# Attention with experts on eight cores: x kept in DRAM as bf16 from pass 1 on, and reloaded through SyncE's queue

## Chip, cores, metric

One Trainium2 chip; the kernel runs on all 8 cores, each with its own half of one batch element's queries. Nothing is exchanged between cores. The metric is the device time of one execution, that of the slowest core.

## The reference, cut to what matters

x has 4 x 4096 x 2048 float32 elements, 16 heads of 128, 8 experts of rank 64.

```python
xq, xk, xv = x @ wq.T, x @ wk.T, x @ wv.T          # split into 16 heads of 128
scores = einsum('bqhd,bkhd->bhqk', xq, xk)
probs  = softmax(scores)
out    = einsum('bhqk,bkhd->bqhd', probs, xv)      # then joined over heads
x = layernorm(x + out @ wo.T)
# FFN: route each token to its best of 8 experts of rank 64
sel = B[e] @ (A[e] @ x) / 64 * max(softmax(x @ Wr.T + br))
x = layernorm(x + sel)
```

## The kernel before, in words

A core scores 2048 queries against 4096 keys. Its input x of the whole batch element, transposed, lies in DRAM as `xch`: 8 tiles t of 512 tokens, each 128 partitions x 8192 float32 (4 MB). On chip there is room for two such tiles as bf16, `XB[0]` and `XB[1]` (`big1`, 2 MB each), tile t going to `XB[t % 2]`.

The projections run in 16 passes hp, one for each head. A pass goes over the 8 tiles: K and V for every tile, Q for tiles 0 to 3 as well, the core's own queries. A job (K, Q or V of a tile) is 16 units of four matmuls (L359, 32 output columns each); behind each V stands a job T, one unit of 16 transposes (L384) for the V before it. That makes 20 jobs of 16 units and 8 of one unit, 328 units a pass. Pass 0 runs before anything else. Each later pass hp is spread over the 64 turns s in which head hp - 1 is scored, some five units a turn.

A turn s on TensorE: the scores of 32 queries with 4096 keys (L404, 8 matmuls, tile `psS`), small gathers and denominators of a group of four turns (`psX`), the projection units of the turn (`psP`), and a part of the values' product of an older group of 16 turns (`psO`, L359, 27 turns behind). VectorE takes the maximum (L678) and flips the probabilities (L699), ScalarE exponentiates (L572) and empties the projection banks (L559 to L564), GpSimd rescales the probabilities (L273) and does small operations on row statistics (L248, L255, L264). Each engine's order is written out by hand, turn by turn.

Reloading x: once V of tile t is projected, `XB[t % 2]` is free. `reload_after[s]` holds, for the turn s in which that happens, the next tile for this buffer (t + 2, or t - 6 of the next pass). In turn s + 1 GpSimd runs `reload` (L235): it waits for the semaphore sPJ of that V job and issues a DMA from `xch` (L239) that casts float32 to bf16, counted on sX[t % 2]. TensorE's job K of the tile waits for that count (L374, `x_count`). Before the reload of tile 2 GpSimd also issues the weights of the next head (`weights`, L222, 3 MB as float32, 1.5 MB as bf16). All of these are casts, on GpSimd's queue. In pass 0, lines 227 to 232 load x.

SyncE (SP) holds the queue of plain copies. In the heads' stage it has only the stores of attention outputs: `store(G)` (L325) waits until ScalarE has emptied group G of 16 turns into `ost[G % 2]` and writes 128 KB to `adram` (L327). ScalarE needs the same `ost` again two groups later. Afterwards SP loads the joined heads from `adram` (L333, 2 MB in rows of 1 KB) and stores y (L351, 1 MB in rows of 8 KB). Behind the last head come the output projection (`psD`, L450) and the experts.

Of the kernel before, what the change touches and what calls it, by code (L numbers as in the profile page):

```python
# [7 lines left out]
BF16 = mybir.dt.bfloat16  # L8
# [14 lines left out]
def dap(t, off, dims):  # L23
    return bass.AP(t, off, [list(d) for d in dims])

def build_nc():
    nc = bass.Bass("TRN2", target_bir_lowering=False)
# [13 lines left out]
    y = nc.dram_tensor("y", [NQ, D], F32, kind="ExternalOutput")  # L42

    adram = nc.dram_tensor("adram", [H, 128, NQ], BF16)

    from contextlib import ExitStack
    ctx = ExitStack()
# [7 lines left out]
    XB = [big1[:, i * 8192:(i + 1) * 8192] for i in range(2)]  # L55
# [51 lines left out]
    def sem(name):  # L107
        return e(nc.semaphore("s_" + name))

    sLd, sLdG = sem("ld"), sem("ldg")  # L110
    sW0, sW = sem("w0"), [sem("wa"), sem("wb")]
    sX = [sem("x0"), sem("x1")]
    sPJ, sPE = sem("proj"), sem("projev")
    sS, sM, sE = sem("score"), sem("max"), sem("exp")
    sSP, sGA, sLE, sBE = sem("spread"), sem("gathered"), sem("least"), sem("below")
# [15 lines left out]
    NSTEP = 64 * H  # L131
    NRB = 16 * H
    NG = 4 * H
    FLAG = 11
    PLAG = 10
    VLAG = FLAG + 16

    jobs, job_no, bank_of, prev_user = [], {}, [], []
    units = [[] for _ in range(H + 1)]

    def add_job(item, bank):
        p = len(jobs)
        prev_user.append(max([q for q in range(max(0, p - 6), p) if bank_of[q] == bank], default=-1))
        job_no[item] = p
        jobs.append(item)
        bank_of.append(bank)
        return p

    mm_jobs = 0
    for hp in range(H):  # L150
        for t in range(8):
            for kind in (("K", "Q", "V") if t < 4 else ("K", "V")):
# [3 lines left out]
                if kind == "V" and back[0] >= 0:  # L156
                    q = add_job(("T",) + back, 1 - bank)
                    p = add_job((kind, hp, t), bank)
                    units[hp] += [(p, k) for k in range(8)] + [(q, 0)] + [(p, k) for k in range(8, 16)]
                else:  # L160
                    p = add_job((kind, hp, t), bank)
# [44 lines left out]
    reload_after = {-1: [(1, 0), (1, 1)]}  # L206
    for s in range(NSTEP):
        for p in turn_jobs(s):
            kind, hp, t = jobs[p]
# [3 lines left out]
                reload_after.setdefault(s, []).append((hp + 1, t - 6))  # L213
    WO_TURN = NSTEP - 64 + 8

    def x_count(hp, t):
        return 16 * (4 * hp + t // 2 + 1)

    with nc.Block() as block:
        @block.gpsimd  # L220
        def _(eng):
            def weights(hp):  # L222
                eng.wait_ge(sPJ, job_no[("V", hp - 2, 7)] + 1)
                eng.dma_start(WB[hp % 2][:, :], wh.ap()[hp, :, :]).then_inc(sW[hp % 2], 16)
# [10 lines left out]
            def reload(hp, t):  # L235
                if hp + 1 < H and t == 2:
                    weights(hp + 1)
                eng.wait_ge(sPJ, job_no[("V", hp, t - 2) if t >= 2 else ("V", hp - 1, t + 6)] + 1)
                eng.dma_start(XB[t % 2][:, :], xch.ap()[t, :, :]).then_inc(sX[t % 2], 16)  # L239

            def spread_out(R):
# [39 lines left out]
            for s in range(NSTEP + PLAG):  # L281
                for hp, t in reload_after.get(s - 1, ()):
                    reload(hp, t)
                if s == WO_TURN:
                    eng.wait_ge(sPJ, len(jobs))
                    eng.wait_ge(sS, NSTEP - 64)
                    wo(0)
                    residual(0)
                    wo(1)
                    residual(1)  # L290
                    wo(2)
                    wo(3)
                R, c = s // 4, s % 4
                if c == 0 and 0 <= R - 1 < NRB:
                    spread_out(R - 1)
                if c == 2 and 0 <= R - 1 < NRB:
                    differences(R - 1)
                if c == 3 and 0 <= R - 1 < NRB:
                    products(R - 1)
                if s >= PLAG:  # L300
                    rescale(s - PLAG)
# [16 lines left out]
        @block.sync  # L318
        def _(eng):
            for i, (dst, src) in enumerate(((identb, identd), (brs, brb), (quad, quadd), (same_row_b, quadbd))):  # L320
                if i:
                    eng.wait_ge(sLd, 16 * i)
                eng.dma_start(dst[:, :], src.ap()[:, :]).then_inc(sLd, 16)

            def store(G):  # L325
                eng.wait_ge(sO, G + 1)
                eng.dma_start(adram.ap()[G // 4, :, (G % 4) * 512:(G % 4 + 1) * 512],  # L327
                              ost[G % 2][:, :]).then_inc(sOS[G % 2], 16)

            def outputs(g):  # L330
                G = NG - 4 + g
                eng.wait_ge(sOS[G % 2], 16 * (G // 2 + 1))
                eng.dma_start(AO[g].rearrange("p (h q) -> p h q", h=16),  # L333
                              dap(adram, g * 512, [[NQ, 128], [128 * NQ, 16], [1, 512]])).then_inc(sAO[g], 16)

            for G in range(NG - 3):
                store(G)
            eng.wait_ge(sAV, NG - 4)
            outputs(0)
            store(NG - 3)  # L340
            store(NG - 2)
            eng.wait_ge(sAV, NG - 1)
            outputs(1)
            outputs(2)
            store(NG - 1)
            eng.wait_ge(sOP, 16)
            outputs(3)

            for i in range(16):
                eng.wait_ge(sN2, i + 1)  # L350
                eng.dma_start(y.ap()[i * 128:(i + 1) * 128, :], obuf[i % 2]).then_inc(sOUT[i % 2], 16)  # L351
            for p in range(2):
                eng.wait_ge(sOUT[p], 16 * 8)

        @block.tensor
        def _(eng):
            def in_strips(out, lhsT, rhs, start, stop):
                for a in range(4):
                    mm = eng.matmul(out[32 * a:32 * a + 32, :], lhsT[:, 32 * a:32 * a + 32], rhs,  # L359
                                    start=start, stop=stop)  # L360
                return mm

            def project(p, k):
                kind, hp, t = jobs[p]
                bank = psP[:, bank_of[p] * 512:(bank_of[p] + 1) * 512]
                if k == 0:
                    if p == 0:
                        eng.wait_ge(sW0, 16)
                    if p == 1:
                        eng.wait_ge(sW[0], 16)  # L370
                    if hp >= 1 and (kind, t) == ("K", 0):
                        eng.wait_ge(sW[hp % 2], 16 * (hp // 2 + 1))
                    if kind == "K":
                        eng.wait_ge(sX[t % 2], x_count(hp, t))  # L374
                    if kind == "T":
                        if p == job_no[("T", 0, 0)]:
                            eng.wait_ge(sLd, 16)
                        eng.wait_ge(sPE, job_no[("V", hp, t)] + 1)
                    if prev_user[p] >= 0:
                        eng.wait_ge(sPE, prev_user[p] + 1)  # L380
                if kind == "T":
                    for j in range(4):
                        for a in range(4):
                            mm = eng.transpose(bank.bitcast(BF16)[32 * a:32 * a + 32, j * 128:(j + 1) * 128],  # L384
                                               VT[t % 2].rearrange("p (u k) -> p k u", k=4)[:, j, 32 * a:32 * a + 32],
                                               identb[:, :])
                    mm.then_inc(sPJ, 1)
                    return
                m = "KQV".index(kind)
                mm = in_strips(bank, WB[hp % 2][:, m * 2048 + k * 128:m * 2048 + (k + 1) * 128],  # L390
                                XB[t % 2][:, k * 512:(k + 1) * 512], start=(k == 0), stop=(k == 15))
                if k == 15:
                    mm.then_inc(sPJ, 1)
# [63 lines left out]
            for p, k in units[0]:  # L457
                project(p, k)
            for s in range(NSTEP + VLAG):
                if s < NSTEP:  # L460
                    scores(s)
                if s % 4 == 2 and 0 <= s // 4 - 1 < NRB:
                    gather(s // 4 - 1)
                if s % 4 == 0 and 0 <= s // 4 - 2 < NRB:
                    denominators(s // 4 - 2)
                if s < NSTEP:
                    for p, k in turn_units(s):
                        project(p, k)
                for q in range(ORATE * (s - OFIRST), min(ORATE * (s - OFIRST + 1), 16 * NIN)) if s >= OFIRST else ():
                    out_project(q // 16, q % 16)  # L470
                u = s - VLAG
                if u >= 0 and AV_FIRST[u % 16] < AV_FIRST[u % 16 + 1]:
                    values(u // 16, AV_FIRST[u % 16], AV_FIRST[u % 16 + 1])
# [361 lines left out]
def _get_nc():  # L835
    global _NC_CACHE
    if _NC_CACHE is None:
        _NC_CACHE = build_nc()
    return _NC_CACHE
# [48 lines left out]
```

## Time and profile before

| | us |
|---|---|
| median of 3 runs | 2988.09 (2976.74 to 2993.79) |
| the profiled execution, device time | 2989.42 |
| its span on the slowest core (core 0) | 2987.9 |
| busy in it: TensorE, VectorE, ScalarE, GpSimd | 2589.2, 2110.2, 1725.8, 1446.2 |

The profile is of one execution, on the core with the longest span. Times are from that span's start. "Busy" leaves out the issue of DMAs and waits for semaphores. The granted clock of TensorE is given as a share of 2.4 GHz: 1 is that level, 0.5 is 1.2 GHz, a value between them a mean over both. A wait "issue" is time of an engine in which nothing that it waited for is seen. A landing time is from a DMA's issue to its last byte, and the KB of an issue are those written. The DMA queue q0 is that of GpSimd's issues, q1 that of SP's, q8 carries the engines' instructions.

### The profile page before, as it was taken

Reading aid. Unit: us, or ns where it says so; the run is one execution under the profiler, and the core shown is the slowest. Engines: PE = TensorE matmul, PEld = TensorE weight load, DVE = VectorE, ACT = ScalarE, POOL = GpSimd, SP = SyncE. Lnnn points to the kernel's source line nnn. Section 1 sums busy time; section 2 is a strip of 40 time slices with the busy share of each in tenths; the row PEclk is TensorE's granted clock in tenths of the full one; section 3 lists DMA queues with packets and bytes.
Section 4 is the critical chain, followed back from the end, with each engine's and each line's share of the span. In section 5 each row is a group of like instructions: output and inputs, shape, how many; then the busy total and the mean of one; then the engine's idle time right before and its main releaser. Section 6 shows DMA issues by size and latency. Waiting matters only on the chain.

```text
span 2987.9 us, 108065 instructions; the slowest of 8 cores (2958.3 to 2987.9 us)
## 1 busy us (share of the span) xinstructions
PE 2589.2 (87%) x44096; PEld 1424.0 (48%) x44096; DVE 2110.2 (71%) x3136; ACT 1725.8 (58%) x3090; POOL 1446.2 (48%) x1964
## 2 busy tenths in 40 slices
PE   4678889889998898989898888989899896899996
PEld 2344545555454554545444454555455552344442
DVE  0067778777787887878778777878787789735544
ACT  1155666656665665656656565656666666536665
POOL 0045555555565565656556555656566557600000
PEclk9899999999999999999999999999999999999998
DMA  8976667676767676666666767667676557253221
GB/s 139 155 130 120 119 125 133 114 139 109 131 122 129 121 134 124 123 125 122 126 114 124 129 111 131 126 118 133 125 136 125 104 101 132 63 150 85 68 68 71
DMA packets 45033, 355.24 MB, mean 119 GB/s; under 512 B 4608, under 2 KB 21120, under 8 KB 23296
## 3 DMA queue, kind: packets, MB, share of 16 engines
q0 software_dynamic: 24192, 314.62, 58.3%
q1 hardware_dynamic: 20352, 33.70, 3.3%
q8 instruction: 356, 5.83, 0.8%
q14 instruction: 133, 1.09, 0.2%
HBM read 637.74 MB, written 25.17 MB: 222 GB/s over the span
## 4 chain that ended last, share of the span: by engine, by line
PE 61%; DMA 23%; issue 8%; DVE 3%; POOL 2%; ACT 2%; DVEq 0%; POOLq 0%; ACTq 0%
PE psP L359 27%; DMA big<-xch 23%; PE psO L359 12%; PE psS L404 10%; PE psD L450 8%; DVE row_stats L678 2%; PE psH L511 2%; PE psE L525 2%; POOL pb L273 1%; PE psP L384 1%; PE psX L359 1%; POOL big L273 1%; ACT big L572 1%; DVE big L699 0%; ACT big L564 0%
## 5 line engine op out<-in xcount | busy, mean ns | idle before, releaser
L678 DVE TENSOR_REDUCE row_stats<-psS 128x1 f32<-128x1024 f32 x1024 | 1249.4, 1220 | 663.2 <-PE psS L404 620.5
L359 PE MATMUL psP<-big 128*32 128x512 bf16 x20480 | 1403.7, 390 | 248.1 <-DMA big<-xch 192.3
L572 ACT ACTIVATE big<-psS,row_stats 128x1024 bf16<-128x1024 f32 x768 | 855.2, 1114 | 655.2 <-DVE row_stats L678 654.7
L359 PEld LDWEIGHTS psP<-big 128*32 128x32 bf16 x20480 | 632.1, 98 | 679.7 <-issue 340.8
L273 POOL TENSOR_SCALAR big<-big,row_stats,rden 128x1024 bf16<-128x1024 bf16 x768 | 913.4, 1193 | 2.7 <-issue 1.2
L404 PE MATMUL psS<-big 128*32 128x512 bf16 x8192 | 694.6, 387 | 64.5 <-ACT big L572 28.7
L359 PE MATMUL psO<-big 128*32 128x512 bf16 x8192 | 707.4, 402 | 15.7 <-issue 15.2
L699 DVE STREAM_TRANSPOSE big<-big 128x512 f32<-128x512 f32 x768 | 543.6, 708 | 1.5 <-POOL big L273 1.3
L255 POOL TENSOR_TENSOR row_stats<-least,row_stats 128x4 f32<-128x4 f32 x256 | 50.9, 199 | 899.6 <-DVE least L685 899.6
L572 ACT ACTIVATE pb<-psS,row_stats 128x1024 bf16<-128x1024 f32 x256 | 285.0, 1113 | 285.6 <-DVE row_stats L678 285.5
L404 PEld LDWEIGHTS psS<-big 128*32 128x32 bf16 x8192 | 274.3, 97 | 295.7 <-issue 130.8
L359 PEld LDWEIGHTS psO<-big 128*32 128x32 bf16 x8192 | 272.8, 99 | 207.4 <-issue 57.8
L273 POOL TENSOR_SCALAR pb<-pb,row_stats,rden 128x1024 bf16<-128x1024 bf16 x256 | 304.3, 1193 | 0.4 <-issue 0.4
L450 PE MATMUL psD<-big 128*128 128x512 bf16 x1024 | 232.6, 379 | 0.0
L699 DVE STREAM_TRANSPOSE big<-pb 128x512 f32<-128x512 f32 x256 | 181.7, 710 | 2.5 <-POOL pb L273 2.4
L450 PEld LDWEIGHTS psD<-big 128*128 128x128 bf16 x1024 | 96.5, 98 | 121.0 <-issue 13.0
L564 ACT CAST big<-psP 128x512 bf16<-128x512 f32 x192 | 110.5, 575 | 72.6 <-PE psP L359 72.6
L572 ACT ACTIVATION_READ_ACCUMULATOR big<-psS,row_stats 128x1 f32 x768 | 148.1, 193 | 0.0
L239 POOL DMA_DIRECT2D big<-xch x120 | 70.7, 589 | 77.1 <-PE psP L359 69.7
L359 PEld LDWEIGHTS psX<-part,quad 128*32 128x32 f32 x2048 | 71.2, 111 | 62.5 <-issue 34.4
L709 DVE TENSOR_TENSOR big<-psD,big 128x512 bf16<-128x512 f32 x52 | 35.7, 686 | 87.4 <-PE psD L450 87.4
L276 POOL DMA_DIRECT2D big<-xres x13 | 7.1, 550 | 175.6 <-DVE big L745 112.8
(80 smaller groups left out, 1398.9 us busy)
## 6 DMA issues: line engine op xcount, KB each, us to landing
big<-xch POOLq DMA_DIRECT2D x128, 2048.0 KB, 15.8
big<-wh POOLq DMA_DIRECT2D x15, 1536.0 KB, 12.1
adram<-ost SPq DMA_DIRECT2D x64, 128.0 KB, 8.4
big<-woch POOLq DMA_DIRECT2D x4, 2048.0 KB, 36.8
big<-adram SPq DMA_DIRECT2D x4, 2048.0 KB, 14.4
y<-big SPq DMA_DIRECT2D x8, 1024.0 KB, 4.3
y<-pb SPq DMA_DIRECT2D x8, 1024.0 KB, 4.0
big<-xres POOLq DMA_DIRECT2D x13, 512.0 KB, 8.6
```

Source lines behind the costliest of these rows:

```text
L239: eng.dma_start(XB[t % 2][:, :], xch.ap()[t, :, :]).then_inc(sX[t % 2], 16)
L255: eng.tensor_tensor(below[:, b:b + 4], least[:, (R % 2) * 4:(R % 2) * 4 + 4], negm[:, b:b + 4], ALU.subtract).then_inc(sBE, 1)
L273: eng.tensor_scalar(p, p, fch[:, b:b + 1], rden[:, b:b + 1], ALU.mult, ALU.mult).then_inc(sRS, 1)
L359: mm = eng.matmul(out[32 * a:32 * a + 32, :], lhsT[:, 32 * a:32 * a + 32], rhs, start=start, stop=stop)
L404: mm = eng.matmul(psS[32 * a:32 * a + 32, (s % 2) * 1024 + j * 512:(s % 2) * 1024 + (j + 1) * 512], QB[h % 2][:, r * 32:(r + 1) * 32], key ...
L450: mm = eng.matmul(psD[:, (n % 2) * 512:(n % 2 + 1) * 512], AO[i // 4][:, dc * 512 + (i % 4) * 128:dc * 512 + (i % 4 + 1) * 128], WO[:, g * ...
L511: mm = eng.matmul(psH[:, :], XT[i % 2][:, mc * 128:(mc + 1) * 128], AT[:, mc * 512:(mc + 1) * 512], start=(mc == 0), stop=(mc == 15))
L525: mm = eng.matmul(psE[:, (yi % 2) * 512:(yi % 2 + 1) * 512], mT[i % 2][:, pair * 128:(pair + 1) * 128], BT[:, pair * 2048 + oc * 512:pair ...
L564: eng.copy(dst[:, t * 512:(t + 1) * 512], bank).then_inc(sPE, 1)
L572: eng.activation(PB[R % 4][:, c * 1024:(c + 1) * 1024], psS[:, (s % 2) * 1024:(s % 2 + 1) * 1024], AF.Exp, bias=negm[:, b + c:b + c + 1], ...
L678: eng.reduce_max(negm[:, b:b + 1], psS[:, (s % 2) * 1024:(s % 2 + 1) * 1024], axis=AX.X, negate=True).then_inc(sM, 1)
L699: eng.transpose(PT[G % 2].bitcast(F32).rearrange("p (b q) -> p b q", b=16)[:, :, beta * 32:(beta + 1) * 32], PB[R % 4][:, c * 1024:(c + 1) ...
```

## The change

A second DRAM tensor, `xbf`, holds x as bf16: for each tile four blocks of 128 partitions x 2048 elements (rows of 4 KB). Tile t is written to it once, in pass 1 + t % 4, so tiles 0 and 4 in pass 1, 1 and 5 in pass 2, 2 and 6 in pass 3, 3 and 7 in pass 4. Up to that pass the tile is loaded as before, by GpSimd's cast from `xch`; after it `reload` on SP loads it from `xbf`, counted on new semaphores sXB. In all 28 loads of x stay casts and 100 come from `xbf`.

`copy_out` runs on SP, behind the reload of the tile after it: it waits until the tile has landed and the copy before it is done, and writes 2 MB from `XB[t % 2]`, counted on sXC. A reload into a buffer that has been copied out waits for that copy, on either engine; one from `xbf` also for its own tile's copy. The stores of attention outputs stand in one loop over the turns with the reloads and the copies, where before they followed one another.

```diff
--- before.py
+++ after.py
@@ -42,6 +42,7 @@
     y = nc.dram_tensor("y", [NQ, D], F32, kind="ExternalOutput")
 
     adram = nc.dram_tensor("adram", [H, 128, NQ], BF16)
+    xbf = nc.dram_tensor("xbf", [8, 4, 128, 2048], BF16)
 
     from contextlib import ExitStack
     ctx = ExitStack()
@@ -110,6 +111,8 @@
     sLd, sLdG = sem("ld"), sem("ldg")
     sW0, sW = sem("w0"), [sem("wa"), sem("wb")]
     sX = [sem("x0"), sem("x1")]
+    sXB = [sem("xb0"), sem("xb1")]
+    sXC = sem("xcopied")
     sPJ, sPE = sem("proj"), sem("projev")
     sS, sM, sE = sem("score"), sem("max"), sem("exp")
     sSP, sGA, sLE, sBE = sem("spread"), sem("gathered"), sem("least"), sem("below")
@@ -213,8 +216,21 @@
                 reload_after.setdefault(s, []).append((hp + 1, t - 6))
     WO_TURN = NSTEP - 64 + 8
 
+    def copy_pass(t):
+        return 1 + t % 4
+
+    copies = [(copy_pass(t), t) for p in range(1, 5) for t in (p - 1, p + 3)]
+    copy_no = {t: n for n, (p, t) in enumerate(copies)}
+
+    def copies_of_slot(hp, t):
+        return [n for n, (p, u) in enumerate(copies) if u % 2 == t % 2 and (p, u) < (hp, t)]
+
+    def from_input(hp, t):
+        return hp <= copy_pass(t)
+
     def x_count(hp, t):
-        return 16 * (4 * hp + t // 2 + 1)
+        return 16 * sum(from_input(p, u) == from_input(hp, t)
+                        for p in range(hp + 1) for u in range(t % 2, 8, 2) if (p, u) <= (hp, t))
 
     with nc.Block() as block:
         @block.gpsimd
@@ -235,7 +251,11 @@
             def reload(hp, t):
                 if hp + 1 < H and t == 2:
                     weights(hp + 1)
+                if not from_input(hp, t):
+                    return
                 eng.wait_ge(sPJ, job_no[("V", hp, t - 2) if t >= 2 else ("V", hp - 1, t + 6)] + 1)
+                if copies_of_slot(hp, t):
+                    eng.wait_ge(sXC, 16 * (copies_of_slot(hp, t)[-1] + 1))
                 eng.dma_start(XB[t % 2][:, :], xch.ap()[t, :, :]).then_inc(sX[t % 2], 16)
 
             def spread_out(R):
@@ -333,8 +353,34 @@
                 eng.dma_start(AO[g].rearrange("p (h q) -> p h q", h=16),
                               dap(adram, g * 512, [[NQ, 128], [128 * NQ, 16], [1, 512]])).then_inc(sAO[g], 16)
 
-            for G in range(NG - 3):
-                store(G)
+            def reload(hp, t):
+                if from_input(hp, t):
+                    return
+                eng.wait_ge(sPJ, job_no[("V", hp, t - 2) if t >= 2 else ("V", hp - 1, t + 6)] + 1)
+                eng.wait_ge(sXC, 16 * (max(copies_of_slot(hp, t) + [copy_no[t]]) + 1))
+                eng.dma_start(XB[t % 2].rearrange("p (k u) -> p k u", k=4),
+                              dap(xbf, t * 4 * 128 * 2048, [[2048, 128], [128 * 2048, 4], [1, 2048]])).then_inc(sXB[t % 2], 16)
+
+            def copy_out(hp, t):
+                if hp != copy_pass(t):
+                    return
+                n = copy_no[t]
+                eng.wait_ge(sX[t % 2], x_count(hp, t))
+                if n:
+                    eng.wait_ge(sXC, 16 * n)
+                eng.dma_start(dap(xbf, t * 4 * 128 * 2048, [[2048, 128], [128 * 2048, 4], [1, 2048]]),
+                              XB[t % 2].rearrange("p (k u) -> p k u", k=4)).then_inc(sXC, 16)
+
+            for s in range(NSTEP):
+                for hp, t in reload_after.get(s - 1, ()):
+                    reload(hp, t)
+                    if t >= 1:
+                        copy_out(hp, t - 1)
+                    elif hp >= 2:
+                        copy_out(hp - 1, 7)
+                G, u = divmod(s - VLAG - 18, 16)
+                if u == 0 and 0 <= G < NG - 3:
+                    store(G)
             eng.wait_ge(sAV, NG - 4)
             outputs(0)
             store(NG - 3)
@@ -371,7 +417,7 @@
                     if hp >= 1 and (kind, t) == ("K", 0):
                         eng.wait_ge(sW[hp % 2], 16 * (hp // 2 + 1))
                     if kind == "K":
-                        eng.wait_ge(sX[t % 2], x_count(hp, t))
+                        eng.wait_ge((sX if from_input(hp, t) else sXB)[t % 2], x_count(hp, t))
                     if kind == "T":
                         if p == job_no[("T", 0, 0)]:
                             eng.wait_ge(sLd, 16)
```

## Rows read from the trace of the kernel before

**Rows 1.** First line of the page.
```profile
span 2987.9 us, 108065 instructions; the slowest of 8 cores (2958.3 to 2987.9 us)
```

**Rows 2.** Windows by stage, core 0: stretch, us, busy PE PEld DVE ACT POOL, PEclk, DMA share, GB/s.
```profile
140.00:774.00 634.00, 545.51 (x10287) 311.96 (x10283) 475.06 (x627) 375.12 (x702) 347.36 (x474) 0.95 0.68 124
...
774.00:2464.00 1690.00, 1503.96 (x28869) 867.24 (x28861) 1327.72 (x1761) 1031.68 (x1934) 982.75 (x1327) 0.96 0.66 123
...
2464.00:2600.00 136.00, 99.47 (x1386) 35.93 (x1380) 124.49 (x182) 87.53 (x159) 99.58 (x132) 0.97 0.44 91
```

**Rows 3.** Timeline of TensorE, 381 to 403 us: start, us, instructions merged.
```profile
381.19 0.63 PE L404 MATMUL psS<-big 128*32 128x512 bf16 x8
...
401.99 0.65 PE L404 MATMUL psS<-big 128*32 128x512 bf16 x8
```

**Rows 4.** Waits of TensorE, 774 to 2464 us: us in total, times, longest.
```profile
PE psP L359 <- DMA big<-xch: 96.4, 29, 6.7
PE psP L359 <- issue: 28.1, 19, 4.7
...
PE psS L404 <- issue: 19.5, 14, 3.2
...
PE psO L359 <- issue: 10.8, 9, 3.0
...
PE psP L384 <- issue: 4.9, 3, 2.2
...
PE psP L384 <- ACT big L564: 17.0, 37, 0.8
```

**Rows 5.** Windows by pass, 5 to 15 (of eleven rows a lowest and a highest clock).
```profile
927.00:1081.00 154.00, 135.19 (x2629) 75.46 (x2621) 120.69 (x161) 93.92 (x177) 88.79 (x121) 0.98 0.66 125
...
1081.00:1235.00 154.00, 137.98 (x2628) 77.41 (x2624) 120.42 (x161) 93.71 (x177) 89.34 (x122) 0.94 0.65 125
```

**Rows 6.** Chain of waits, 1350 to 1375 us: start, us, what.
```profile
1351.65 0.65 PE psP L359 x12
...
1354.96 1.03 POOL big L273
...
1356.10 17.19 DMA big<-xch
```

**Rows 7.** The page's DMA issues: KB each (as written), us to landing.
```profile
big<-xch POOLq DMA_DIRECT2D x128, 2048.0 KB, 15.8
big<-wh POOLq DMA_DIRECT2D x15, 1536.0 KB, 12.1
```

**Rows 8.** Timeline of TensorE, 603 to 613 us (in brackets: idle before it).
```profile
611.68 1.62 PE L359 MATMUL psP<-big 128*32 128x512 bf16 x15 [2.75 <-issue]
```

**Rows 9.** DMA view, 608 to 612 us: packets, MB, share of 16 engines.
```profile
q0 software_dynamic: 33, 0.54, 83.2%
...
q8 instruction: 1, 0.02, 1.5%
```

**Rows 10.** DMA view, 774:2464, then 2464:2600; waits of TensorE, 2464:2988.
```profile
q8 instruction: 232, 3.80, 0.9%
...
q8 instruction: 12, 0.20, 0.6%
...
PE psA L508 <- issue: 0.6, 4, 0.2
```

**Rows 11.** Landing times by line: L327 (adram store), L351 (y), L333 (adram load).
```profile
DMA to landing us min/median/max: 1.7/8.4/17.3
...
DMA to landing us min/median/max: 3.8/4.2/5.3
...
DMA to landing us min/median/max: 9.1/14.4/23.2
```

**Rows 12.** Waits of TensorE, 140 to 774 us.
```profile
PE psP L359 <- DMA big<-xch: 40.6, 9, 13.7
PE psP L359 <- issue: 23.6, 17, 2.8
```

## Prediction, made before the changed kernel was run

> **What bounds the kernel now.** I read the spans of the cores first: core 0 is the slowest and the one profiled, 2987.9 us, the others lie up to 30 us below it [rows 1]. The device time of that execution was 2989.42 us, the median of the three runs 2988.09, so differences worked out on the span can be taken off the median as they are.
>
> The table by stages cuts the span at the passes [rows 2]. Pass 0, projections alone, ends at 140 us. From 140 to 774 heads 0 to 3 are scored while passes 1 to 4 project, from 774 to 2464 heads 4 to 14 while passes 5 to 15 project; then comes the last head, and the output projection with the experts. The stage from 774 to 2464 is 1690 us, over half of everything, and there TensorE is busy 1504 us of it, VectorE 1328. TensorE's clock shows 0.96 there.
>
> How long would that stage be if nothing stalled TensorE? The timeline of TensorE gives the spacing of the score groups in a quiet stretch: from 381.19 to 401.99 us ten turns pass [rows 3], 2.08 us a turn. Eleven heads of 64 turns are 704 turns, 1464 us. So 1690 - 1464 = 226 us of this stage are stalls and what follows from them. The waits of TensorE say which [rows 4]: 96.4 us in 29 waits for a cast of x to land; 63.3 us (28.1 + 19.5 + 10.8 + 4.9, the four largest groups) in 47 waits put down to "issue", when no operand was missing; 17.0 us for ScalarE. The rest is clock: over eleven windows, one for each pass, the granted clock runs from 0.94 to 0.98, mean 0.966 [rows 5]. 3.4% of 1690 us is 57 us, lost where the clock stood at 1.2 GHz and not at 2.4.
>
> Why x is late: the chain around 1356 us [rows 6]. The projections of a tile end at 1352.3 (1351.65 + 0.65), but GpSimd issues the cast into the freed buffer at 1356.10 only, behind a rescaling of 1.03 us that stands before it in its order; the cast takes 17.19 us and lands at 1373.3. The median cast lands in 15.8 us [rows 7]. A pass has 328 units of projection in 64 turns. A tile with K, Q and V has 49 units, 19.9 us at 2.08 us a turn; a tile with K and V has 33, 13.4 us. With two buffers a cast has as long as one tile's work. 15.8 us plus a few for the issue fits into 19.9, not into 13.4: the second half of each pass waits.
>
> The "issue" waits: in the stall of 2.75 us that ends at 611.68 [rows 8], the DMA view of 608 to 612 us shows the cast queue busy 83% and one packet of the instruction queue among its wide packets [rows 9]. From 774 to 2464 us there are 232 such packets beside a DMA share of 0.66; from 2464 to 2600 there are 12 at a share of 0.44 [rows 2, 10], and from 2464 to the end TensorE shows 0.6 us of "issue" waits [rows 10]. I read these stalls as the program of TensorE arriving late, held up by packets of casts. The Trainium skill (Runtime: NRT & Kernel Launch, Instruction fetch mechanics) says that crossing a block of instructions is mostly hidden. By that the 63 us would have another cause and the change would leave them; that is the first rival below.
>
> **The change part by part.** Bytes first. A cast reads 4 MB of float32 and writes 2 MB. 128 loads of x are issued now [rows 7]. After the change 28 remain casts (8 in pass 0, 8 in pass 1, then 6, 4, 2), 100 become copies of 2 MB, and 8 copies of 2 MB are written.
>
> *How long a bf16 reload takes* the trace doesn't show. Nearest rows: on the same queue the quickest 128 KB store lands in 1.7 us, the median 1 MB of y in 4.2 [rows 11]. The 896 KB between them cost 2.5 us, so 2 MB land in 4.2 + 2.9 = 7.1 us. The upper bound: a 2 MB read from DRAM in 1 KB rows lands in 9.1 us at the shortest, 14.4 in the median and 23.2 at the longest [rows 11]. 4 KB rows lie between 1 KB and 8 KB; I take 7.1, nearest to the rows of 8 KB, bounds 7 to 14.4. The issue moves from GpSimd to SP, which stands there and waits with nothing but stores behind it, so the 3.8 us between the end of the projections and the issue fall to under 1. 7 to 8 us against 13.4: x is never late. Where a weight load runs beside it (tile 2, 12.1 us median [rows 7]) the two need 12.1 + 7.1 = 19.2 us, against 19.9 for tile 1's work: just in time.
>
> *Passes 5 to 15, x waits:* 96.4 us in 29 waits go to 0. Bounds 80 to 96.
>
> *Passes 5 to 15, fetch stalls:* casts of x and weights occupy 8 x 15.8 + 12.1 = 139 us of a pass of 154 (1690/11). Afterwards it is 8 x 7.1 + 12.1 = 69 us of 137 (my sum's 1504/11), and of those only the weights' 12.1 have wide packets. If any transfer holds a fetch up, 63.3 x 69/137 = 32 us stay; if only wide packets do, 63.3 x 12.1/137 = 6. I take 18 left, between the two, a gain of 45; bounds 0 to 58.
>
> *Passes 5 to 15, clock:* it falls after stalls. Waits of 96 + 45 out of 96 + 63 + 17 go, 80%; of the 57 us I take 45, bounds 25 to 50.
>
> Sum for that stage: 96 + 45 + 45 = 186 us; 1690 - 186 = 1504, 40 above the stall-free 1464. TensorE remains the bound: VectorE's 1328 us in 704 turns are 1.89 a turn, 0.19 under TensorE's 2.08, so its own work is the next limit and not far off. If that cover is gone, no more than the difference 1464 - 1328 can be at stake, and my sum stays above both.
>
> *Passes 1 to 4.* x waits here are 40.6 us in 9 waits [rows 12]; 13.7 of them are one wait at tile 0 of pass 1, before any copy. A copy out of tile t is issued on SP behind the reload of t + 1 and runs beside it. What it costs that reload: 128 KB stores, 8 rows of 1 KB on each of the 16 engines, land in 1.7 us at the quickest but in 8.4 in the median [rows 11], so a small packet seems to wait for a wide one, about turn by turn. A cast has 128 rows, 8 wide packets on each engine; 8 of the copy's 32 rows slip in between, a quarter of the 7.1 - 1.7 = 5.4 us that its bytes take: 1.3 us. The upper bound is the whole 7.1. By the Trainium skill (DMA: Bandwidth & Descriptors, Queues, rings and completion order) a DMA engine changes queues only after a whole packet of several descriptors; by that the copy costs nearer the upper bound. It can matter at four tiles only, those behind copies of 1, 4, 5 and 6 whose reload is a cast and has no slack: 5 to 28 us in all, and the next cast into that buffer waits for the copy (about 15.8 + 1.3 + 4 = 21 us after its issue), up to 7 us behind a K and V tile, which tiles 6 and 7 can half absorb. I take +12. On the other side, of 24 reloads in passes 2 to 4 12 are short: x waits of 5, fetch stalls of 10 (the largest group of them alone is 23.6 [rows 12]), clock 5. Net -8; bounds -25 to +25.
>
> *What is free.* Pass 0, the last head and the tail have the same code. SP waits more, but behind it stand only stores of attention outputs, whose staging buffer is wanted again 32 turns later. GpSimd sheds 100 of its DMA issues and the waits in front of them; it isn't the bound (983 of 1690 us busy [rows 2]), so nothing is counted. New semaphore waits in front of reloads are met long before from pass 5 on, the copies being passes old.
>
> Sum: 2988 - 186 - 8 = 2794 us.
>
> **The rivals.**
> - *The fetch stalls stay*, because a fetch is held up by 4 KB packets as it is by wide ones, or because they never came from transfers. For it: a load of 512 rows of 4 KB on SP's queue is nowhere in the trace; against it: [rows 10]. Then 96 us of waits and 96/176 of the 57 us of clock, 31, are gained, 127, and passes 1 to 4 lose 5: 2866. Chance 0.15.
> - *The stalls hand over to the next wait.* A turn is a ring: scores, maximum, exponent, scores. TensorE at 2.08 and VectorE at 1.89 us a turn leave little slack, and waits for ScalarE (17.0 us [rows 4]) may grow where the pauses that let it catch up are gone. If half of the sum comes back: 2988 - 97 = 2891. Against it: the quiet stretch of [rows 3] holds ten turns with no such wait. Chance 0.07.
> - *Nothing gained*: the copies in passes 1 to 4 at their upper price and most of the sum lost to the ring. Within 0.5%, 2973 to 3003. Chance 0.03.
> - *Slower*: the reload on SP's queue is long. With L for its time a pass waits at two of its K and V tiles, 2 x (L - 13.4), and once L - 19.9 behind a K, Q and V tile. At L = 23.2, the longest of [rows 11], that is 19.6 + 3.3 = 23 us a pass against 8.8 now, +14; less 4 for fetches, +10 in 11 passes: 3098. It decides from about L = 20 us. 14.4, the median in 1 KB rows, is still below. Chance 0.05.
>
> **How the numbers follow.** The forecast case has 0.70 and its own range is 2750 to 2835: the unstalled 1464 with the best of passes 1 to 4 would give 2737, and a gain of 153 gives 2835. With the first rival in it the range is 2742 to 2872, which leaves the other three cases out. This kernel's measurement tells about 0.5%, 15 us, from no change. Faster: 0.70 + 0.15 + 0.07 = 0.92; same 0.03; slower 0.05.
>
> **What would show it.** Landings of x from the copy near 7 us; no TensorE wait on x after 774 us; "issue" waits of passes 5 to 15 near 18 us; clock 0.98 or more there; a pass of 137 us where it was 154; in passes 1 to 3 x waits as large as before or somewhat larger. I am wrong if "issue" waits stay near 63 us, if the reload lands later than 13 us, or if waits of TensorE for ScalarE grow by tens of us.

## The result, and the profile after

The changed kernel takes 2764.11 us (median of 4 runs) where the kernel before takes 2986.68 (4 runs), a gain of 223 us. The forecast was 2794 in 2742 to 2872. One of the changed kernel's four runs (2838.45) ran in a slower state of the chip, in which the cores of one die show a lower clock; without it the median is 2758.75, and the ratio, 0.925 with a 95% interval of 0.921 to 0.929, and all times below leave such runs out.

The page of the kernel after, profiled on core 5, its slowest: first line, busy shares, TensorE in 40 slices, clock and DMA, queues, and last the chain that ended last.

```profile
span 2756.9 us, 108202 instructions; the slowest of 8 cores (2740.7 to 2756.9 us)
## 1 busy us (share of the span) xinstructions
PE 2518.8 (91%) x44096; PEld 1484.4 (54%) x44096; DVE 2111.9 (77%) x3136; ACT 1727.3 (63%) x3090; POOL 1389.6 (50%) x1864
...
PE   5668889999999999999999999999999977999995
...
PEclk9889999999999999999999999999999999999998
DMA  8996755675544444444434444444433345633211
...
q1 hardware_dynamic: 77376, 260.20, 26.4%
q0 software_dynamic: 9792, 104.89, 22.3%
...
PE 77%; DMA 9%; issue 6%; DVE 5%; ACT 3%; POOL 1%; DVEq 0%; ACTq 0%; POOLq 0%
```

The chain that ended last, before:

```profile
PE 61%; DMA 23%; issue 8%; DVE 3%; POOL 2%; ACT 2%; DVEq 0%; POOLq 0%; ACTq 0%
```

VectorE and ScalarE do what they did, in a shorter span; GpSimd, with 100 issues of DMAs fewer, is busy 1389.6 us for 1446.2. From the seventh slice on TensorE is busy nine tenths or more up to the last head, and the DMA engines, mostly at six or seven tenths before, stand at three or four from the twelfth slice on. In the chain that ended last, DMA has fallen from 23% to 9% of the span.

The windows by stage, against [rows 2]; the passes' starts are taken from the first score group of each head.

```profile
142.00:751.00 609.00, 536.52 (x10279) 312.05 (x10283) 474.99 (x627) 374.10 (x699) 337.87 (x458) 0.96 0.66 156
751.00:2231.00 1480.00, 1440.57 (x28869) 926.72 (x28860) 1328.84 (x1761) 1033.54 (x1937) 935.22 (x1243) 1.00 0.43 141
2231.00:2368.00 137.00, 100.67 (x1384) 36.60 (x1380) 124.91 (x182) 87.62 (x159) 99.57 (x132) 0.96 0.47 90
```

Passes 5 to 15 went from 1690 to 1480 us at a clock of 1.00, passes 1 to 4 from 634 to 609. In passes 5 to 15 TensorE's busy time for the same 28869 matmuls fell from 1504.0 to 1440.6 us and its idle time from 186.0 to 39.4. Pass 0 (140 and 142), the last head (136 and 137) and the tail (388 and 389) stayed.

Waits of TensorE in passes 5 to 15 (us in total, times, longest), against [rows 4]:

```profile
PE psP L430 <- ACT big L610: 19.5, 42, 0.8
PE psP L405 <- issue: 11.9, 14, 1.9
PE psS L450 <- issue: 6.2, 7, 1.9
PE psO L405 <- issue: 0.6, 2, 0.4
PE psX L405 <- issue: 0.5, 2, 0.3
PE psP L430 <- issue: 0.4, 1, 0.4
```

No wait for x is left. The "issue" waits are 19.6 us in 26. Before, the four groups of [rows 4] made 63.3 in 45, and a fifth, which [rows 4] leave out, makes it 68.2 in 50:

```profile
PE psX L359 <- issue: 4.9, 5, 1.5
```

The wait for ScalarE rose from 17.0 to 19.5.

That "issue" waits are waits for instructions can be read from the traces. Number TensorE's instructions (matmuls, weight loads and those of its sequencer) in their order: in passes 5 to 15 of this kernel and of the one before, on all cores, each of the 602 "issue" waits stands at the same place, give or take two, in blocks of 256 instructions, where only 3% to 5% of its other waits do. Nearly all of them (99% in the kernel before, all in this one) end 1.1 to 1.8 us after a packet of the instruction queue, 16 KB each (3.80 MB in 232, [rows 10]); of times taken at random 10% would.

The page's DMA issues, against [rows 7]:

```profile
big<-xbf SPq DMA_DIRECT2D x100, 2048.0 KB, 9.0
big<-xch POOLq DMA_DIRECT2D x28, 2048.0 KB, 16.8
big<-wh POOLq DMA_DIRECT2D x15, 1536.0 KB, 14.3
xbf<-big SPq DMA_DIRECT2D x8, 2048.0 KB, 16.0
adram<-ost SPq DMA_DIRECT2D x64, 128.0 KB, 9.0
```

A reload lands in 9.0 us instead of 15.8. Weights land later (14.3 for 12.1), and in passes 5 to 15 nobody waits for them.

### The profile page after: what moved, and what is told of

Its sections match the earlier page's. It is cut to its first block, busy times and chain, and to the rows that moved or that the text cites. A ratio compares the mean times of both kernels' runs of the same rounds, so it can differ in the third digit from the quotient of the medians.

```text
span 2756.9 us, 108202 instructions; the slowest of 8 cores (2740.7 to 2756.9 us)
## 1 busy us (share of the span) xinstructions
PE 2518.8 (91%) x44096; PEld 1484.4 (54%) x44096; DVE 2111.9 (77%) x3136; ACT 1727.3 (63%) x3090; POOL 1389.6 (50%) x1864
## 3 DMA queue, kind: packets, MB, share of 16 engines
q0 software_dynamic: 9792, 104.89, 22.3%
## 4 chain that ended last, share of the span: by engine, by line
PE 77%; DMA 9%; issue 6%; DVE 5%; ACT 3%; POOL 1%; DVEq 0%; ACTq 0%; POOLq 0%
PE psP L405 34%; PE psO L405 15%; PE psS L450 13%; DMA big<-xch 9%; PE psD L496 8%; DVE row_stats L724 3%; PE psH L557 2%; PE psE L571 2%; PE psP L430 1%; ACT big L618 1%; ACT big L610 1%; PE psX L405 1%; DVE big L745 1%; PE psT L531 0%; POOL pb L293 0%
## 5 line engine op out<-in xcount | busy, mean ns | idle before, releaser
L405 PE MATMUL psP<-big 128*32 128x512 bf16 x20480 | 1374.8, 383 | 120.8 <-DMA big<-xch 89.6
L405 PEld LDWEIGHTS psP<-big 128*32 128x32 bf16 x20480 | 665.1, 97 | 486.6 <-issue 166.1
L450 PE MATMUL psS<-big 128*32 128x512 bf16 x8192 | 686.8, 382 | 49.5 <-ACT big L618 28.8
L405 PE MATMUL psO<-big 128*32 128x512 bf16 x8192 | 698.2, 394 | 5.4 <-issue 5.0
L450 PEld LDWEIGHTS psS<-big 128*32 128x32 bf16 x8192 | 286.2, 95 | 254.1 <-issue 94.4
L405 PEld LDWEIGHTS psO<-big 128*32 128x32 bf16 x8192 | 283.6, 97 | 169.6 <-issue 29.1
L430 PE MATMUL psP<-identb,big 128*32 128x128 bf16 x2048 | 57.9, 221 | 26.9 <-ACT big L610 26.5
## 6 DMA issues: line engine op xcount, KB each, us to landing
big<-wh POOLq DMA_DIRECT2D x15, 1536.0 KB, 14.3
```

What stands on the lines that cost most here:

```text
L450: mm = eng.matmul(psS[32 * a:32 * a + 32, (s % 2) * 1024 + j * 512:(s % 2) * 1024 + (j + 1) * 512], QB[h % 2][:, r * 32:(r + 1) * 32], key ...
```

## Experiments

A kernel with one profiled run is compared by its passes 5 to 15, from the window of its slowest core, and by the median over its eight cores where that is given. On that median the kernel before needs 622.9 us for passes 1 to 4 and 1684.3 for passes 5 to 15, the changed one 607.5 and 1477.0; profiled again on another chip it needs 612.0 and 1477.7.

### Fewer bytes on the old queue

```diff
--- before
-                eng.dma_start(XB[t % 2][:, :], xch.ap()[t, :, :])...
+                n = 4096 if hp >= 5 else 8192
+                eng.dma_start(XB[t % 2][:, 0:n], xch.ap()[t, :, 0:n])...
```

> The kernel before with one thing changed: from pass 5 on the cast loads only the first half of each x tile (2 MB read, 1 MB written; the second half of the buffer keeps old data, so half of x is left out of the computation there). Queue, engine and place of issue stay. Theory (what counts is how long a reload occupies the DMA engines): landings near 8.5 us, TensorE's waits for x in passes 5 to 15 near 0, 'issue' waits 15 to 30 us where they were 63 or more, granted clock 0.99 to 1.00, and the eleven passes take 1475 to 1500 us, as with the change. Rival (it is leaving GpSimd's cast queue that counts): the x waits go, but 'issue' waits stay near 60 us, the clock near 0.98, and the eleven passes take 1560 to 1590 us.

Window of passes 5 to 15, its waits, its casts of x:

```profile
768.00:2257.00 1489.00, 1446.60 (x28862) 890.10 (x28857) 1329.02 (x1760) 1033.69 (x1937) 986.18 (x1329) 1.00 0.41 79
```

```profile
PE psP L385 <- ACT big L565: 20.4, 43, 1.1
PE psS L405 <- issue: 7.1, 9, 2.1
PE psP L360 <- issue: 4.1, 6, 1.6
PE psO L360 <- issue: 3.3, 4, 1.8
PE psP L360 <- DMA big<-xch: 2.3, 4, 0.7
```

```profile
big<-xch POOLq DMA_DIRECT2D x87, 1024.0 KB, 8.8
```

1489 us against 1480 for the change, and a clock of 1.00 as there, on GpSimd's queue, in GpSimd's order, as a cast. The "issue" waits are 17.1 us in 21. The rival (leaving the cast queue is what counts) falls: what counts is that a reload occupies the engines for a shorter time, 8.8 us here and 9.0 with the change.

### The bf16 reload issued by GpSimd

```diff
--- changed kernel, in reload() of gpsimd; the reload of sync is gone
                 eng.wait_ge(sPJ, ...)
+                if not from_input(hp, t):
+                    eng.wait_ge(sXC, ...)
+                    eng.dma_start(XB[t % 2]..., dap(xbf, ...)).then_inc(sXB[t % 2], 16)
+                    return
```

> The changed kernel with its reloads from the bf16 copy issued by GpSimd in the old place, not by SP. Theory (bytes count, the queue does not): landings 8 to 10 us after issue, about 4 us later issue, together just inside the 13.4 us of a K and V tile: x waits 0 to 20 us in passes 5 to 15, 'issue' waits 15 to 30 us, eleven passes 1475 to 1510 us. Rival (the queue counts): 'issue' waits 45 us or more and eleven passes over 1540 us.

```profile
762.00:2261.00 1499.00, 1448.85 (x28866) 880.07 (x28855) 1329.98 (x1761) 1032.77 (x1938) 1002.65 (x1330) 1.00 0.42 139
```

```profile
PE psP L399 <- issue: 12.4, 11, 2.2
...
PE psP L399 <- DMA big<-xbf: 3.5, 5, 1.0
```

```profile
big<-xbf POOLq DMA_DIRECT2D x87, 2048.0 KB, 9.3
```

1499 us (median over the cores 1499.6), "issue" 22.3 us in 22. So SP's queue and the earlier issue together are worth 23 us of the 207 (1684.3 - 1477.0); the rest comes with the bytes, as with half of the cast above. 9.3 us plus the late issue in GpSimd's order just touches the 13.4 us of a K and V tile: five short waits. The Trainium skill (DMA: Bandwidth & Descriptors, Issuing engines are not separate DMA queues) says that DMAs run on the same 16 DMA engines whichever engine started them, and that issuing from several engines saves only time of their sequencers; a landing of 9.3 us here against 9.0 and 9.3 in the two profiles of the changed kernel agrees.

### No reload of x from pass 5 on

```diff
--- changed kernel
-                if from_input(hp, t):
+                if from_input(hp, t) or hp >= 5:
                     return
...
-                    if kind == "K":
+                    if kind == "K" and hp < 5:
```

> The changed kernel without any reload of x from pass 5 on (the projections run on the tiles that lie in the buffers, so x is left out of the computation there but for two tiles). Shows what is left when x costs no transfer at all. Theory: of 19.6 us of 'issue' waits in passes 5 to 15 some 5 us stay (weight loads and stores), the eleven passes take 1460 to 1470 us, 10 to 20 less than with the change. Rival (the rest of these waits has nothing to do with transfers): 15 us or more stay and the eleven passes take 1475 to 1480 us.

```profile
761.00:2216.00 1455.00, 1431.94 (x28886) 883.42 (x28880) 1328.18 (x1762) 1033.52 (x1937) 939.08 (x1243) 1.00 0.08 18
```

```profile
PE psP L430 <- ACT big L610: 20.6, 44, 0.8
PE psP L405 <- issue: 1.4, 2, 1.0
PE psO L405 <- issue: 0.9, 1, 0.9
PE psS L450 <- issue: 0.2, 1, 0.2
```

With a DMA share of 0.08 the "issue" waits fall to 2.5 us in 4, below the 5 expected. After the change they come with the transfers of x, the reading on which the prediction's term for fetch stalls stood. The stage takes 1455 us, under the 1460 to 1470 expected and 9 less than the 1464 that I had called free of stalls.

### Width and number of the rows

The same 2 MB, laid out in `xbf` in rows of another length, in copy and reload alike:

```diff
--- changed kernel, here for 256 bytes (64 rows a partition)
-  XB[t % 2].rearrange("p (k u) -> p k u", k=4),  dap(xbf, ..., [[2048, 128], [128 * 2048, 4], [1, 2048]])
+  XB[t % 2].rearrange("p (k u) -> p k u", k=64), dap(xbf, ..., [[128, 128], [128 * 128, 64], [1, 128]])
```

16 KB rows:

> The changed kernel with xbf laid out in rows of 16 KB, one for each partition, both in the copy and in the reload. Theory as in the prediction (a fetch waits for the packet ahead of it, and wide packets hold it longer): landings 7 to 9 us, 'issue' waits of passes 5 to 15 rise from 19.6 to 30 to 45 us, eleven passes 1490 to 1510 us. Rival (only the share of time in which transfers run counts, width does not): 'issue' waits stay 15 to 22 us and the eleven passes at 1475 to 1485 us.

256 byte rows:

> The changed kernel with xbf laid out in rows of 256 bytes (64 for each partition and tile), which makes reload and copy longer at the same bytes. Tests the rival 'slower' of the prediction and its formula: with L the landing time, a pass waits 2 x (L - 13.4) us at K and V tiles and L - 19.9 behind a K, Q and V tile where these are positive, and fetch stalls and clock come back beside it. Theory: at L = 13 the eleven passes stay under 1500 us; at L = 16 some 57 us of x waits and 1560 us in all; at L = 23 about 250 us of x waits and 1780 us. Rival (it is the number of rows that holds up instruction fetches, whatever L is): 'issue' waits of 60 us or more even where no x wait appears.

1 KB rows:

> The changed kernel with xbf in rows of 1 KB (16 for each partition and tile). In rows of 256 bytes the reload landed in 12.6 us, TensorE hardly waited for x (5.3 us), yet its 'issue' waits in passes 5 to 15 came to 136 us; in rows of 4 KB they were 19.6, of 16 KB 26.3. Theory 'a fetch is held up as long as the load on SP's queue still has rows to move', so it goes by the landing time: with 1 KB rows landing in 9.5 to 10.5 us the waits are 25 to 50 us. Theory 'the number of rows counts' (512 an engine at 256 bytes, 128 at 1 KB, 32 at 4 KB): 45 to 70 us though the landing is hardly later than 9.0. Theory 'rows under 512 bytes are a case of their own': 18 to 25 us, as with 4 KB.

512 byte rows:

> The changed kernel with xbf in rows of 512 bytes (256 rows an engine for each load). So far the 'issue' waits of passes 5 to 15 are 26.3 us at 16 KB, 19.6 at 4 KB, 24.0 at 1 KB (landing 9.4 us) and 136 us at 256 bytes (landing 12.6). Theory 'number of rows': 40 to 80 us. Theory 'a fetch is held until the load is nearly through, and the stalls set in once that takes longer than TensorE's stock of instructions lasts': it goes by the landing; at 9.5 to 10.5 us some 25 to 45 us. Theory 'the 256 byte row is a case of its own': 20 to 28 us.

The waits of the 256 byte kernel in passes 5 to 15, and its window:

```profile
PE psP L405 <- issue: 63.1, 32, 4.0
PE psS L450 <- issue: 24.9, 14, 3.9
PE psO L405 <- issue: 21.7, 13, 4.2
PE psP L430 <- ACT big L610: 18.0, 38, 1.1
PE psX L405 <- issue: 16.8, 7, 3.2
PE psP L430 <- issue: 9.8, 5, 3.2
PE psP L405 <- DMA big<-xbf: 5.3, 5, 1.8
```

```profile
774.00:2435.00 1661.00, 1497.36 (x28868) 918.21 (x28864) 1329.11 (x1760) 1032.92 (x1937) 935.38 (x1243) 0.97 0.59 126
```

| rows of | rows an engine | landing, us | "issue" waits, us (times) | passes 5 to 15, median of cores, us |
|---|---|---|---|---|
| 16 KB | 8 | 9.0 | 26.3 (26) | 1483.0 |
| 4 KB (the change) | 32 | 9.0 | 19.6 (26) | 1477.0 |
| 4 KB (the change, again) | 32 | 9.3 | 22.3 (25) | 1477.7 |
| 1 KB | 128 | 9.4 | 24.0 (31) | 1484.8 |
| 512 bytes | 256 | 10.6 | 49.1 (43) | 1521.2 |
| 256 bytes | 512 | 12.6 | 136.3 (71) | 1648.0 |

(The slowest core, but for the last column.) The 256 byte kernel has no x wait to speak of, just as its 12.6 us against 13.4 say, and yet nearly all of the gain is gone: 2962 us (one run) where the kernel before took 2962 to 2981 on the same chip, median 2967. A load can be early enough for its own user and still cost 136 us, at the one who fetches instructions beside it. The formula of the prediction's slower rival stood for the x waits (none below 13.4), its total did not: under 1500 was expected for a landing of 13. What its rival said came instead: "issue" waits of 60 us or more where hardly an x wait appears.

Width, which I had made the reason in the prediction, carries little: eight packets of 16 KB an engine gave "issue" waits of 26.3 us where 32 of 4 KB gave 19.6 and 22.3 (medians of the cores 23.9 against 17.5 and 17.9; the stage is 6 us longer), below the 30 to 45 expected for width and above the 15 to 22 for no effect. The eight cast packets of 8 KB cost no more than the 32 either. From 4 KB down it is the other way round: the more rows, the longer the waits. 1 KB rows gave 24.0 us, below the bands for the landing time (25 to 50) and the number of rows (45 to 70), inside that for no effect down to 512 bytes (18 to 25). 512 byte rows gave 49.1, a little above the band for the landing time (25 to 45) and inside that for the number of rows (40 to 80); that 256 bytes alone are a case of their own is out.
```profile
L361 SPq MOVE_SHAPE big<-xbf x100: 24/24/56, 287.8 to 2246.6; - x100
L361 SPq DMA_DIRECT2D big<-xbf x100: 673/674/778, 287.9 to 2246.7; - x100
```

(Rows of 512 bytes; ns of one, least, median and most.) So the number of packets alone is not it: an engine moves 128 packets of 1 KB for a reload in rows of 1 KB and in rows of 256 bytes, with 24.0 and 136.3 us of waits. Rows, landing and this form change together in these kernels, so which of them holds the fetch stays open. Landing alone can't be it: casts of 15.8 us [rows 7] gave 68.2 us, half of what rows of 256 bytes gave at 12.6. What no run did is to make a load of 4 KB rows longer without more rows.

### The copies alone

```diff
--- changed kernel
     def from_input(hp, t):
-        return hp <= copy_pass(t)
+        return True
```

> The eight copies out and the waits for them stay, every reload is the cast from the input. Measures the price of the copies alone against the kernel before. Theory as in the prediction (a copy's rows slip in between the wide packets, 1.3 us up to 7.1 us at four late tiles, plus later reissues): passes 1 to 4 take 12 us more than before (median of the cores 623 to 635), bounds 5 to 28; passes 5 to 15 as before, 1684. Rival (a queue is drained by several rows at a time, so each copy costs its whole time): 28 us or more.

Window of passes 1 to 4 and the larger waits, against [rows 12]:

```profile
142.00:789.00 647.00, 546.77 (x10283) 311.16 (x10283) 475.09 (x627) 375.59 (x702) 347.29 (x471) 0.94 0.75 148
```

```profile
PE psP L405 <- DMA big<-xch: 43.7, 10, 13.3
PE psP L405 <- issue: 22.5, 15, 3.5
PE psS L450 <- issue: 12.5, 7, 3.1
```

The last of them before the change:

```profile
PE psS L404 <- issue: 8.9, 7, 2.4
```

The median over the cores is 635.0 us, 12 more than before, what was expected; passes 5 to 15 take 1691, and the cores of the kernel before lie between 1670 and 1700. The place is another than I had named, though: the x waits are 43.7 us where [rows 12] have 40.6. Of the 13 us between 634 and 647 the reloads make 3; all "issue" waits rose by 5 (40.9 to 45.6), those for ScalarE by 4 (6.1 to 10.1), and TensorE's busy time by 1 at a clock of 0.94 for 0.95.

### When to copy

```diff
--- changed kernel (copies taken in the order of tiles)
     def copy_pass(t):
-        return 1 + t % 4
+        return 1              # or 0; or 0 if t < 2 else 1
```

For tiles copied in pass 0 SP issues the copies before the loop over the turns, and the casts of pass 0 into the same buffer wait for them.

> The changed kernel itself, on the same chip as the three below. All theories expect 2755 to 2770 us and a ratio of 0.925 to the kernel before; it is the yardstick for the other two timed ones.

> All eight tiles are copied out in pass 1, none later, so passes 2 to 4 reload from the copy as well. Theory (price of a copy about 1.3 to 7 us at tiles without slack, gain of each pass freed of casts 20 to 25 us): pass 1 goes from 161 to about 175 us, passes 2 to 4 from 158, 148 and 139 to 134 to 136 each; together 29 us less than the changed kernel, 2735. Rival (copies side by side with casts cost their whole time): pass 1 goes to 200 us and the total stays at 2755 to 2770.

> All eight tiles are copied out in pass 0, where TensorE waits for casts of x and the DMA engines are 92% busy. Passes 1 to 15 reload from the copy only. Theory: 8 copies of 5.4 us add up to 43 us to pass 0, I take 35 (140 to 175 us); passes 1 to 4 go from 607 to 545 us; together 27 us less than the changed kernel, 2737. Rival (pass 0 has no slack at all and the copies hold up the casts into the same buffers too): pass 0 grows by 60 us or more, and the kernel is no faster than the changed one.

> Tiles 0 and 1 are copied out in pass 0, the other six in pass 1; so the first two reloads of pass 1, for which TensorE waits 13 us at the end of pass 0, come from the copy. Theory: pass 0 grows by about 2 x 7 = 14 us (55 us for eight copies there were measured), pass 1 shrinks by the 13 us wait and two copies: 0 to 10 us less than with all copies in pass 1, 2732 to 2742. Rival (the wait at the end of pass 0 is the weights' cast, not x): pass 1 shrinks by under 5 us and the kernel is 5 to 12 us slower than with all copies in pass 1.

All copies in pass 1, windows of passes 1 to 4:

```profile
144.00:322.00 178.00, 131.80 (x2371) 68.85 (x2375) 111.57 (x145) 90.51 (x171) 75.12 (x105) 0.90 0.89 209
322.00:460.00 138.00, 132.43 (x2651) 77.60 (x2647) 121.92 (x162) 94.62 (x179) 86.00 (x116) 1.00 0.43 140
```

All in pass 0, window of pass 0:

```profile
0.00:203.00 203.00, 88.16 (x1400) 42.43 (x1400) 0.00 (x0) 16.57 (x28) 6.20 (x15) 0.79 0.92 172
```

| copies in | pass 0, us | passes 1 to 4, us | ratio to before, or times |
|---|---|---|---|
| passes 1 to 4 (the change, again) | 140.0 | 612.0 | 0.928 (0.924 to 0.932) |
| pass 1 | 140.8 | 582.0 | 0.918 (0.916 to 0.921) |
| pass 0 | 194.7 | 546.8 | 2753.65 and 2766.45 us, the chip of the two above |
| pass 0 (tiles 0, 1), pass 1 | 153.8 | 570.0 | 2737.26 and 2739.02 us, another chip |

(Stages are medians over the cores.) The kernel with all eight copies in pass 1 beats both: it takes 2736 to 2747 us in four runs, median 2740, where the changed kernel on the same chip takes 2766 and 2773. Pass 1 grows from 161 to 179 us (175 expected) and passes 2 to 4 fall to 135, 133 and 134; net 29 us, the number expected. In pass 0 the copies cost 55 us, between the 35 of the theory and the 60 of its rival, and passes 1 to 4 give back 65: by the stages 10 us less than the change and not the 27 expected. The whole times, 2754 and 2766 against 2766 and 2773, are hardly clear of their scatter. Pass 0 is bound by DMA at a share of 0.92, and the copies' bytes stand in its path. The first two tiles alone in pass 0 cost 13 us there and give 12 in passes 1 to 4, against all in pass 1: even, so moving copies to pass 0 pays nothing. The times of that kernel lie in the range expected (2732 to 2742), but come from a chip whose kernel before was faster (2967), so I compare the stages only.

## Why the prediction was right, and where it missed

- **What bounds the kernel.** Right: two K and V tiles a pass waited for casts, and with the reload down to 9.0 us no wait for x was left. 96.4 us to 0, as forecast. Put to their tiles, 76.8 of the 96.4 us are waits for tiles 5 and 7, behind the K and V tiles 4 and 6; 14.0 us are for tile 2, whose cast runs beside the weights and lands in 23.0 (median), which the prediction's account of the waits (the second half of each pass) left out.
- **Reload time.** Missed: 7.1 us was taken, 9.0 measured, 7.8 at the least. It was worked out from stores of y, which write to DRAM; reads from DRAM in rows of 4 KB and of 16 KB both take 9.0, so it isn't the length of the rows. It cost nothing, since 13.4 us was the limit.
- **Fetch stalls.** The term held: 63.3 us in the four groups of [rows 4] to 19.1 in the same ones (11.9 + 6.2 + 0.6 + 0.4), a gain of 44 where 45 was taken. Its reason held in part. They are waits for instructions, and they come with transfers (2.5 us without x loads). That wide packets hold the fetch and narrow ones don't is not so: 16 KB rows cost 4 to 7 us more, 256 byte rows 117. So the 18 us left, taken between two sizes for this effect, were near the 19.1 by luck. The Trainium skill's rule that crossing a block of instructions is mostly hidden (Runtime: NRT & Kernel Launch, Instruction fetch mechanics) agrees with the kernel without x loads (2.5 us in 1455), and not with the one of 256 byte rows (136.3 us in 1661 at a DMA share of 0.59).
- **Clock.** Mis-sized, 45 us for what was 57 by the mean clock and 63 by TensorE's busy time (1504.0 to 1440.6): the clock stands at 1.00 in passes 5 to 15, against a mean of 0.966 over windows such as [rows 5]. I shared the loss out over all stalls by their length, the many short ones too. But without x loads 20.6 us of waits for ScalarE, none over 0.8 us, cost no clock at all, and on the eight cores of the changed kernel it fell to 1.2 GHz four times in passes 5 to 15, each time behind a single wait of 2.4 to 2.8 us. Before the change it fell 194 times, in the median behind one of 3.7 us. The long stalls carried the loss, and nearly all of them went.
- **The unstalled stage.** 1464 us was too long; without x loads it takes 1455, with 23 us of short waits still in it. Between the two rows of [rows 3] lies one slow turn, from 397.31 to 400.02 us, 0.7 over the mean of the others.
- **Passes 1 to 4.** -8 was taken; the profiled cores show 634 and 609, the medians over the cores 622.9 and 607.5, so -15, inside the bounds. The copies' +12 was right as a sum, not near the upper bound of 28, but by another way: at x waits of 3 us, as shown above. What the short reloads give was the mis-sized term: 27 us (635.0 - 607.5) for the 20 taken. The x waits of passes 1 to 3, forecast as large as before or larger, came somewhat smaller, 33.4 us for 37.2 on the profiled cores.
- **The sum.** 186 us was forecast for passes 5 to 15 and 210 came on the profiled cores, 207 in the medians. Of the 210, 147 are idle time (186.0 to 39.4): 96.4 from x, 48.6 from all "issue" groups (68.2 to 19.6), less 2.5 for ScalarE before the transposes, and 4 from small waits that went. The other 63 are TensorE's busy time, the clock above all; by its mean it gives 57, and the 6 between the two stay open. So the forecast fell short by the clock (18), the small waits (4) and the "issue" waits (4), less the 2.5 for ScalarE.
- **The rivals.** The ring of scores, maximum and exponent took back 2.5 us of ScalarE's wait and no more. "The fetch stalls stay" fell with 19.6 us. The slower rival would have needed a landing of 20 us. The runs showed a nearer one that I had not listed in this form: the same bytes in rows of 256 bytes, at 12.6 us, give next to nothing in the end (2962 for 2967).

## What to carry to other kernels

Where a load is too long for the time that double buffering gives it, its price is the wait, the clock lost behind the wait, and the stalls of whoever fetches instructions through the same engines; shortening the transfer pays all three, and halving its bytes did it here whichever queue issued it. Pay a conversion once and early, here in one pass rather than spread over four; but not in a stage that DMA already bounds. Look at the "issue" waits of the busiest engine beside the landing times: a load that arrives in time can still be the expensive one.

## What the runs showed of the hardware that I had not expected

- Rows of 512 and 256 bytes on SP's queue raised TensorE's "issue" waits from 19.6 to 49.1 and 136.3 us in the same work, while the load landed only 1.6 and 3.6 us later and hardly anybody waited for it (0 and 5.3 us).
- A reload of 2 MB takes 9.0 us in 8 rows an engine, 9.0 and 9.3 in 32 (two profiles), and 9.4 in 128; the same from GpSimd's queue takes 9.3, and a cast that reads the same 2 MB and writes 1 MB takes 8.8.
- 49.1 us of "issue" waits of at most 2.6 us left TensorE's granted clock at 0.99; before the change 165 us of waits for x and for instructions, single ones up to 6.7 us, left it at 0.966.
- All of TensorE's "issue" waits in passes 5 to 15 stand at one place in blocks of 256 of its instructions: they are waits for the next block, and what they cost goes by the transfers beside it, from 2.5 us to 136.3 for the same work.
